# Inverse norms of queries and keys: one power instruction on GpSimd in place of twelve small VectorE instructions

## The edit

VectorE now only takes the maximum of the sums of squares with 1e-24, into `SV`. GpSimd, after its four rotation sums, raises `SV` to the power -0.5 in one instruction on 128 x 32 elements, with a constant tile `MHALF` as exponent. VectorE waits for this before its two multiplications, GpSimd before its own two.

```diff
-        SA = sb("SA", [128, 32])
+        MHALF = sb("MHALF", [128, 32])
...
                             dve.wait_ge(ss_done, 4 * G + 4)
-                            rsqrt(SV[:, :], SY[:, :], SA[:, :], SS[:, :], ALU.max, 1e-24, rn_step, RN * G,
-                                  k_norm, seen(2 * G))
+                            dve.wait_ge(sy_done, seen(G))
+                            vec.tensor_scalar(out=SV[:, :], in0=SS[:, :], scalar1=1e-24, scalar2=None, op0=ALU.max)\
+                               .then_inc(sv_done, 1)
+                            dve.wait_ge(sy_done, G + 1)
                             dve.wait_ge(rot_add, 4 * G + 2)
...
-                        pool.wait_ge(rn_step, RN * (G + 1))
+                        pool.wait_ge(sv_done, G + 1)
+                        pool.wait_ge(q_norm, seen(2 * G))
+                        pool.wait_ge(k_norm, seen(2 * G))
+                        gp.tensor_tensor(out=SY[:, :], in0=SV[:, :], in1=MHALF[:, :], op=ALU.pow).then_inc(sy_done, 1)
+                        pool.wait_ge(sy_done, G + 1)
                         pool.wait_ge(rot_add, 4 * G + 4)
...
+            gp.memset(MHALF[:, :], -0.5).then_inc(mhalf_set, 1)
+            pool.wait_ge(mhalf_set, 1)
```

More of the change, by code:

```diff
@@ L250, in hybrid_kernel @@
         rot_add = sem("rot_add")
-        rn_step = sem("rn_step")
+        sv_done = sem("sv_done")
+        sy_done = sem("sy_done")
+        mhalf_set = sem("mhalf_set")
         q_norm = sem("q_norm")
```

## The computation

```python
def l2norm(t):
    return t / jnp.maximum(jnp.linalg.norm(t, axis=-1, keepdims=True), 1e-12)

def attn_layer(x, Wqkv, qs, ksc, Wo):
    qkv = x @ Wqkv
    q, k, v = jnp.split(qkv, 3, -1)            # 16 heads of 64 each
    q = l2norm(q) * qs
    k = l2norm(k) * ksc
    q = q * cos * scale + rotate_half(q) * sin * scale
    k = k * cos * inv + rotate_half(k) * sin * inv
    out = local_attention(q, k, v)             # windows of 32 tokens
    return out.reshape(b, n, INNER) @ Wo
```

## Baseline

| | |
|---|---|
| time, median of 3 runs | 6067.42 us (6052.69 to 6077.66) |
| span of the profiled execution | 6056.7 us |
| TensorE matmul busy | 4590.5 us (76%) |
| VectorE busy | 4637.2 us (77%) |
| ScalarE busy | 2338.1 us (39%) |
| GpSimd busy | 1723.4 us (28%) |
| chain that ended last | VectorE 54%, TensorE 19%, issue 17%, DMA 4%, ScalarE 4% |

### Its profile

The page is one execution under the profiler, slowest core; times in us unless marked ns, Lnnn a source line. Parts: engine busy times, 40 slices in busy tenths (PEclk is TensorE's granted clock), DMA queues, the critical chain, the costliest instruction groups (busy, mean ns, idle before and its releaser), DMA issues.

```text
span 6056.7 us, 163278 instructions
## 1 busy us (share of the span) xinstructions
PE 4590.5 (76%) x63963; PEld 2760.8 (46%) x63995; DVE 4637.2 (77%) x9748; ACT 2338.1 (39%) x4021; POOL 1723.4 (28%) x1461
## 2 busy tenths in 40 slices
PE   4555787888878888888655546878888887878887
PEld 1222355555555555555411113555555554555554
DVE  3444788888888888888645456888888888888886
ACT  1221344444444444444222213444444444444443
POOL 1000233333333333333200002333333333333332
PEclk6666899999999999999866667999999999999999
DMA  2111001101111010110111110011010110100100
GB/s 64 17 17 17 15 26 33 36 24 40 30 33 33 26 41 26 35 34 23 38 15 20 16 20 21 24 34 37 24 41 27 34 37 23 41 27 25 34 24 23
DMA packets 144574, 174.60 MB, mean 29 GB/s; under 512 B 40323, under 2 KB 90367, under 8 KB 142303
## 3 DMA queue, kind: packets, MB, share of 16 engines
q1 hardware_dynamic: 143838, 163.88, 11.0%
HBM read 54.35 MB, written 8.78 MB: 10 GB/s over the span
## 4 chain that ended last, share of the span: by engine, by line
DVE 54%; PE 19%; issue 17%; DMA 4%; ACT 4%; SPq 1%; DVEq 1%; ACTq 0%
DVE ROTB L598 6%; DVE ROTB L592 5%; DVE QN L633 5%; DVE SA L300 4%; DVE SS L586 4%; DVE MXS L617 4%; DVE SMS L638 4%; DVE PB L621 3%; PE M L751 2%; DVE ON L658 2%; PE S L892 2%; PE R L774 2%; DVE SA L311 2%; DVE SY L314 2%; DVE SA L309 2%
## 5 line engine op out<-in xcount | busy, mean ns | idle before, releaser
L1199 POOL TENSOR_TENSOR QN<-ROTB 128x512 f32<-128x512 f32 x768 | 975.8, 1271 | 2431.8 <-DVE ROTB L598 2387.7
L847 PE MATMUL R<-W,XS 128*128 (+1 forms) x1536 | 798.2, 636 | 44.9 <-issue 24.8
L1081 ACT ACTIVATE ROTB<-R 128x512 f32<-128x512 f32 x768 | 434.7, 591 | 930.8 <-PE R L847 930.8
L586 DVE TENSOR_REDUCE SS<-ROTB 128x8 f32<-128x512 f32 x768 | 522.1, 680 | 324.7 <-ACT ROTB L1081 229.4
L1212 POOL TENSOR_TENSOR QN<-QN,SY 128x512 f32<-128x512 f32 x384 | 574.8, 1515 | 457.3 <-DVE SY L314 457.3
L1091 ACT ACTIVATE PB<-PB 128x512 f32<-128x512 f32 x384 | 241.7, 629 | 894.2 <-DVE PB L621 894.2
L892 PE MATMUL S<-KT,QT 64*32 64x64 f32 x24576 | 481.2, 230 | 59.9 <-issue 59.5
L1169 POOL TENSOR_TENSOR TAB<-CON,QSC 128x256 f32<-128x256 f32 x198 | 144.1, 729 | 1336.0 <-DVE Y L330 1336.0
L592 DVE TENSOR_TENSOR ROTB<-R,TAB 128x512 f32<-128x512 f32 x768 | 522.4, 680 | 0.0
L598 DVE TENSOR_TENSOR ROTB<-R,TAB 128x512 f32<-128x512 f32 x768 | 522.2, 680 | 0.0
L473 DVE TENSOR_REDUCE MXA<-M 128x1 f32<-128x512 f32 x512 | 329.3, 686 | 250.6 <-PE M L751 239.8
(11 more groups left out here) (165 smaller groups left out, 7919.1 us busy)
## 6 DMA issues: line engine op xcount, KB each, us to landing
VT<-VT SPq DMA_DIRECT2D x960, 64.0 KB
VT<-VT SPq DMA_DIRECT2D x192, 192.0 KB
W<-in_L_ffn_Wqkv_dram SPq DMA_DIRECT2D x12, 1536.0 KB, 6.6
WO<-in_L_ffn_Wo_dram SPq DMA_DIRECT2D x12, 512.0 KB, 4.5
WO<-in_L_ffn_Wo_dram SPq DMA_DIRECT2D x24, 256.0 KB, 5.3
scr_parts<-GG SPq DMA_DIRECT2D x8, 768.0 KB, 3.7
VT<-scr_parts SPq DMA_DIRECT2D x48, 128.0 KB
W<-in_L_ffn_W_dram SPq DMA_DIRECT2D x12, 341.0 KB, 2.9
```

Of the source, the lines that this page charges most:

```text
L586: vec.reduce_sum(SS[:, 8 * j:8 * j + 8], SQ[:, bk, :].rearrange("p (h f) -> p h f", f=LD), axis=AX)\
L847: ten.matmul(QBK[j % 2], XS[:, 128 * m:128 * m + 128], W[:, (step // B) % 2, T * j:T * j + T], start=True, stop=True).then_inc(qk_mm, 1)
L1081: sca.activation(SQ[:, j % 2, :], QBK[j % 2], ACT.Square).then_inc(sq_done, 1)
L1199: gp.tensor_tensor(out=QN[:, j, :], in0=T1[:, j % 2, :], in1=T2[:, j % 2, :], op=ALU.add)\
```

## Expected

VectorE was taken to set the pace. Per block, 2.33 us less 0.15 us handovers and a 1.4 us power saved 0.8 us, 154 us in all; four fifths kept, 123 us, gave 5945 us, between 5790 and 6130.

## Timing with the edit

The edit cost 10.3% of the run time.

The changed kernel takes 6686.33 us (median of 3 runs, 6682.37 to 6686.81) against 6067.42 us before. The ratio is 1.1027, 95% interval 1.1000 to 1.1055. The forecast was 5945 us.

What follows compares the result with a forecast made beforehand.

Steps and rivals of the forecast that it cites:

- the price of the power: GpSimd's power on 32 elements, once per block: guessed at some eighteen times a sum's work per element, 1.4 us.
- break-even: Power on GpSimd: the work per element, near thirty times a sum's, at which the change would neither gain nor lose.
- the rival of the other side: A power of 3.5 us leaves VectorE idle 1.3 us longer per block, about 6310 us; slower had chance 0.28.
- The frame around the price: VectorE's chain per block: of 3.8 us only 2.33 us after GpSimd's last sum winnable, about 2.2 us less the power.
- The two handovers between engines: Handovers between engines around the power, per block: some 0.15 us off the winnable 2.33 us.
- The share of a gain said to be lost at TensorE: TensorE, then late with scores for VectorE's row maximum: four fifths of 154 us kept, 123 us.
- GpSimd's sum holds VectorE's shift: Chain's second instruction, the shift: 1.27 us, exactly as long as GpSimd's last rotation sum, so seemingly held by it.

## Looking back

### Why the prediction was wrong

**The main cause.** The power of 128 x 32 elements on GpSimd takes 5.44 us, and VectorE waits for all of it, 192 times. With a product put in the power's place, waits unchanged, the instruction took 0.25 us and the kernel 5637.31 us; with the power it takes 6686.33 us. The change won 2.1 us per block by taking the chain off VectorE and paid 5.2 us more than a cheap operation for what it put on GpSimd.

**The step that failed: the price of the power, put at eighteen times the work of a sum per element and so at 1.4 us.** No row of the trace before had a power, and the prediction said so, but a guess within a factor of two of break-even then carried the forecast and a chance of 0.62 for faster. On 8 columns in place of 32 the power took 1646 ns in place of 5438: 158 ns per column, against 2.1 ns for a sum, which is 75 times, and 0.38 us fixed. The range ended where a power takes about 2.5 us by the prediction's sum, and even the rival of the other side, 3.5 us and 6310 us, was too small. The GPSIMD Engine Reference of the Trainium skill (Elementwise, side-by-side cycle accounting; the clock by Specifications) puts a sum at about 2.6 cycles of 1.2 GHz per element, 2.2 ns as an estimate. The trace agrees with that, 2.1 ns. By the two runs with a power, a sum's rate is no guide to a power's.

**The frame around the price held.** The prediction saw that the old chain of 3.76 us hides 1.4 us behind GpSimd's last rotation sum, because the power has to queue behind that sum too, so that break-even lies near 2.2 us and not near 3.8. With the measured price it gives (5.44 - 2.2) x 192 = 622 us slower; 619 us were measured. The fit is closer than the sum deserves, as two terms that it lacks nearly cancel: 95 us more of VectorE waiting for TensorE's scores and 80 us less of its waiting for the squares, nearly all of that at the head of VectorE's loop. The two handovers between engines, put at 0.15 us, were nearly nothing: in one block of the changed kernel the power starts at 2063.37 us, where the row of the sum ends at 2063.44, and VectorE's multiply starts 0.04 us after the power's end.

**The share of a gain said to be lost at TensorE, one fifth, was about right, but it was hidden behind another gain that the prediction did not see.** With the cheap product in place the kernel gained 424 us, more than the 401 us by which the 192 stretches from the maximum on `SV` to the query multiply became shorter (2.09 us each). VectorE's row maximum did wait longer for TensorE, 174.2 us in place of 110.5. But 78 us of the gain are no part of the stretch: VectorE's wait for issue at the head of its loop, 4.0 us in each step of the second stack, went with the chain (in all 93.0 us before, and 15.2 to 15.4 us in the four kernels without the chain). The rest, 346 us, is some 86% of the 401 us. With the power in place the same 78 us held the loss down, against 95.4 us of longer waiting for TensorE.

**Not the other explanations.** GpSimd's work as such cost no time here: with the old chain kept and the same power run aside, GpSimd was busy 1036 us longer and the kernel took 6060.51 us against 6061.14. TensorE's clock fell (mean 0.873 to 0.804) as TensorE idled behind the wait, but with products added that brought it back to 0.856 the kernel took 6732.27 us, and VectorE's wait for the power stayed at 1284.7 us. That wait, less the chain that left, is 593.8 us more for VectorE, of 623.9 us between the two profiled spans; what part the clock has in the remainder stays open. That GpSimd's sum holds VectorE's shift, as the prediction read it, fits all rows (1.27 us beside a sum of 1.27 us, 0.18 us for the next integer instruction of the same shape). The changed kernel's trace has a case without a sum: a shift on 128 x 4, 0.17 us by its median, took 1.16 us where GpSimd was filling a tile of 128 x 8192, and the two ended 0.03 us apart (3350.92 and 3350.89 us). A kernel that parts shift and sum was not tried.

### What to carry to other kernels

One instruction in place of twelve is a gain only if its own time is known; an operation that no row of the trace shows needs a measurement of its own before it goes on the path, and until then the chances belong near even. The break-even is read first: the time that leaves the path, less what the new engine must finish before it can start. Here, as an estimate, a power on GpSimd would have broken even near 2.6 us, some 14 columns: on a straight line between 8 columns (1646 ns, 5861.06 us) and 32 (5438 ns, 6686.33 us), against 6061.14 us before. Without the 78 us that came unasked at the head of VectorE's loop it is near 2.2 us.

### What was not expected of the hardware

- The power's time goes by columns (1646 ns on 8, 5438 on 32) and was the same on the two kinds of data tried: 5427 to 5467 ns on sums of squares as they come, a median of 5433 ns on the constant 1/128.
- GpSimd's instructions differ in what they do to VectorE beside them. The rotation sum goes with a shift of 1.26 us on 128 x 32 integers, which is as long as the sum, and beside GpSimd's products of 128 x 256 two of VectorE's copies took 0.67 and 0.64 us; beside the power, VectorE's copies of up to 128 x 128 take their usual 0.21 to 0.23 us. The GPSIMD Engine Reference of the Trainium skill (Specifications) says that GpSimd's way to SBUF is shared with VectorE, with contention for some of VectorE's instructions. The rows beside sums and products agree with it; beside the power no run here shows any. It does not strike each instruction alike: VectorE's two query multiplies both run beside GpSimd's key multiplies, and the first, which starts 0.04 us ahead of them, takes 0.69 us and the second 1.53.
- Eleven instructions fewer per block in VectorE's loop (of the chain of twelve the first stays) went with 78 us less beside their own time. With them the second stack's loop began each step with 4.0 us of waiting for issue, and 162 or 163 packets went through one queue for instructions; without them it was 0.4 us and 44 packets, in every run. The first stack, with the same code, never had it. The Runtime: NRT & Kernel Launch page of the Trainium skill (Instruction fetch mechanics) says that most engines hold a window of two 16 KiB blocks of program and that a taken branch out of this window makes the sequencer fetch first. The packets and the place of the wait, at the head of the loop, agree with that; that the place of the loop in these blocks decides it was not tried.
